# Initial clears on three engines, the parts of batch 0 first, its stacks loaded by halves of the heads

## The diff under test

The clears of the stacks `ks[0]` and `qs[1]` move from VectorE to ScalarE, as a copy with scale 0. VectorE clears `qs[0]` first, then normalises batches 0 and 1 and splits batch 0, and only then clears the other three stacks around the normalising of batch 2. GpSimd clears one of its three `vext` buffers ahead of the first inverse deviation and the other two after the split of batch 0. The row of ones is a tile of 128 partitions x 64 in place of 2 x 4096, with the same number of elements. The stacks of batch 0 are loaded as two halves of the heads, six transfers each, and the scores of heads 0 to 7 wait for the first half alone. TensorE no longer waits for all clears before the maxima of batch 0.

```diff
-        onerow = sb("onerow", [2, H * T], BF16)
+        onerow = sb("onerow", [128, 2 * H * T // 128], BF16)
...
-                sp.dma_start(ks[i][SHIFT:SHIFT + 2, :, :], onerow[:, :].rearrange("p (h n) -> p h n", h=H)).then_inc(ones_in, 16)
+                sp.dma_start(ks[i][SHIFT:SHIFT + 2, :, :], onerow[:, :]).then_inc(ones_in, 16)
...
+            def stack_first():
+
+                sp.wait_ge(parts_out[0], 16)
+                for half in range(2):
+                    heads = slice(half * HALF, (half + 1) * HALF)
+                    for c, n in RUNS:
+                        for dst, first in ((qs, 0), (ks, 6 - n)):
+                            sp.dma_start(dst[0][KD * c:KD * (c + n), heads, :],
+                                         scratch[0, first:first + n, :, heads].rearrange("c d h n -> (c d) h n")).then_inc((first_stacked, stacked[0])[half], 16)
+
...
             for b in range(2):
                 store_parts(0, "A", b)
-                sp.wait_ge(zeroed, 2 * b + 2)
-                stack_heads(0, "A", b)
+                sp.wait_ge(zeroed, b + 1)
+                sp.wait_ge(zeroed_act, b + 1)
+                if b == 0:
+                    stack_first()
+                else:
+                    stack_heads(0, "A", b)
+            sp.wait_ge(first_stacked, 96)
             sp.wait_ge(onerow_set, 1)
-            sp.wait_ge(zeroed, 6)
+            sp.wait_ge(zeroed, 4)
...
-            start((invert_std, "x", 0))
-            for i in range(3):
+            pool.memset(onerow[:, :], 1.0).then_inc(onerow_set, 1)
+            pool.memset(vext[0][:, :], 0.0).then_inc(pool_const, 1)
+            pool.wait_ge(pool_const, 7)
+            pool.memset(vext[0][:, :].rearrange("p (c d) -> p c d", d=VSTEP)[:, :, KD:KD + 1], 1.0).then_inc(pool_const, 1)
+            start((invert_std, "x", 0), (invert_std, "x", 1))
+            pool.wait_ge(split, 3)
+            for i in (1, 2):
                 pool.memset(vext[i][:, :], 0.0).then_inc(pool_const, 1)
-            pool.wait_ge(pool_const, 9)
-            for i in range(3):
+            pool.wait_ge(pool_const, 10)
+            for i in (1, 2):
                 pool.memset(vext[i][:, :].rearrange("p (c d) -> p c d", d=VSTEP)[:, :, KD:KD + 1], 1.0).then_inc(pool_const, 1)
-            start((invert_std, "x", 1))
-            pool.memset(onerow[:, :], 1.0).then_inc(onerow_set, 1)
...
-                if h == 0:
+                if known(i) and i == 0:
+                    if h % HALF == 0:
+                        pe.wait_ge((first_stacked, stacked[0])[h // HALF], 96)
+                elif h == 0:
                     pe.wait_ge(stacked[r], 96 * (turn3(kind, k, off) + 1))
...
-                if slot[0] == "maxima A0":
-                    pe.wait_ge(zeroed, 6)
...
-                    act.wait_ge(pool_const, 12)
+                    act.wait_ge(pool_const, 12 if i else 8)
...
+            for stack in (ks[0], qs[1]):
+                words = stack[:, :, :].bitcast(F32)
+                act.activation(words, ident[:, 0:1].unsqueeze(2).to_broadcast([128, H, T // 2]), ACT.Copy, scale=0.0).then_inc(zeroed_act, 1)
...
-            for b in range(3):
-                if b == 0:
-                    clear(qs[b])
-                norm_x(0, b, 0)
-                norm_x(0, b, 1)
-                if b > 0:
-                    clear(qs[b])
-                norm_x(0, b, 2)
-                if b == 1:
-                    for n in range(3):
-                        split_parts(0, "A", 0, n)
-                clear(ks[b])
+            clear(qs[0])
+            for b in range(2):
+                for part in range(3):
+                    norm_x(0, b, part)
+            for n in range(3):
+                split_parts(0, "A", 0, n)
+            clear(ks[1])
+            for part in range(3):
+                norm_x(0, 2, part)
+            clear(qs[2])
+            clear(ks[2])
```

More of the change, by code:

```diff
@@ L275, in sandwich_kernel @@
         zeroed = sem("zeroed")
+        zeroed_act = sem("zeroed_act")
         ones_in = sem("ones_in")
@@ L287, in sandwich_kernel @@
         stacked = [sem(f"stacked{i}") for i in range(3)]
+        first_stacked = sem("first_stacked")
         v_ps = sem("v_ps")
```

## The computation

```python
x = x + layernorm(attn(layernorm(x)))        # x: 16 batches x 256 tokens x 128, 16 heads of 8
x = x + layernorm(ffn(layernorm(x)))
# attn: q, k, v = x @ Wq.T, x @ Wk.T, x @ Wv.T ; softmax(q k^T / sqrt(128)) v
# ffn: n1 = ln(x)*g+b ; two attention modules over n1 (16 heads of 8), mixed by a softmax of mean(n1) @ rw + rb
#      x = x + mix ; n2 = ln(x)*g+b ; top 2 of 8 experts by mean(n2) ; x + sum_e p_e * gelu(n2 w1[e]) w2[e]
```

## The kernel as it stood

| | |
|---|---|
| median of 3 runs | 929.38 us (928.85 to 929.64) |
| the profiled execution, its own time | 930.2 us |
| its span | 928.2 us |
| granted TensorE clock, mean | 0.983 |
| TensorE (PE) busy | 850.3 us, 92% |
| VectorE (DVE) busy | 720.4 us, 78% |
| ScalarE (ACT) busy | 636.9 us, 69% |
| GpSimd (POOL) busy | 263.8 us, 28% |
| PE busy from 0 to 10, 10 to 20, 20 to 30, 30 to 40 us | 0.93, 5.80, 2.06, 7.74 us |
| first scores of batch 0 | at 29.86 us |
| first shifted scores of batch 0 | at 42.33 us |
| ScalarE's 128x512 passes (parts<-qk) | 640 ns each |

### One profiled run, no edit

The page is one execution under the profiler, slowest core; times in us unless marked ns, Lnnn a source line. Parts: engine busy times, 40 slices in busy tenths (PEclk is TensorE's granted clock), DMA queues, the critical chain, the costliest instruction groups (busy, mean ns, idle before and its releaser), DMA issues.

```text
span 928.2 us, 25189 instructions
## 1 busy us (share of the span) xinstructions
PE 850.3 (92%) x7652; PEld 505.7 (54%) x7652; DVE 720.4 (78%) x1865; ACT 636.9 (69%) x1384; POOL 263.8 (28%) x412
## 2 busy tenths in 40 slices
PE   3587599999999999999999999999999997978995
PEld 2233355555565655565556565655556554534885
DVE  7665687888888888888888878787879795753666
ACT  2257377787778787777777777777777776646651
POOL 5202423232324232333233333323232121100233
PEclk9999799999999999999999999999999999989998
DMA  5522522222222222222222222232323135110011
GB/s 153 104 41 91 104 79 81 72 84 69 81 67 75 75 75 77 70 82 69 85 63 75 74 72 82 64 89 61 93 59 94 42 54 96 34 28 2 12 40 41
DMA packets 56534, 65.18 MB, mean 70 GB/s; under 512 B 5723, under 2 KB 50396, under 8 KB 51868
## 3 DMA queue, kind: packets, MB, share of 16 engines
q1 hardware_dynamic: 54754, 63.74, 26.2%
q10 hardware_dynamic: 1728, 0.79, 0.3%
HBM read 42.69 MB, written 20.97 MB: 69 GB/s over the span
## 4 chain that ended last, share of the span: by engine, by line
PE 77%; DVE 5%; issue 5%; DMA 4%; ACT 4%; POOL 2%; DVEq 1%; ACTq 0%; SPq 0%; POOLq 0%
PE o_ps L718 21%; PE e_ps L700 20%; PE s_ps L690 17%; PE miscY L641 4%; PE miscX L616 3%; DMA ks<-part_scratch 3%; PE miscY L647 3%; ACT probs L817 2%; PE miscX L681 2%; PE miscY L628 2%; DVE rowmax L1038 2%; DMA qs<-shiftrow 1%; PE miscX L672 1%; PE o_ps L774 1%; PE miscX L679 1%
## 5 line engine op out<-in xcount | busy, mean ns | idle before, releaser
L1038 DVE TENSOR_REDUCE rowmax<-s_ps 128x2 f32<-128x512 f32 x768 | 515.3, 685 | 140.3 <-PE s_ps L690 136.2
L817 ACT ACTIVATE probs<-e_ps 128x512 f32<-128x512 f32 x768 | 444.0, 597 | 174.7 <-PE e_ps L700 168.6
L690 PE MATMUL s_ps<-ks,qs 126*128 126x256 bf16 x1536 | 299.0, 276 | 25.0 <-DMA ks<-part_scratch 15.7
L700 PE MATMUL e_ps<-qs,ks 128*128 128x256 bf16 x1536 | 298.4, 276 | 14.0 <-ACT probs L817 7.8
L718 PE MATMUL o_ps<-probs,vext 128*32 128x256 f32 x3072 | 247.6, 395 | 0.1
L700 PEld LDWEIGHTS e_ps<-qs,ks 128*128 128x128 bf16 x1536 | 120.1, 98 | 153.2 <-ACT probs L817 88.5
L690 PEld LDWEIGHTS s_ps<-ks,qs 126*128 126x128 bf16 x1536 | 148.3, 99 | 56.9 <-DVE rowmax L1038 20.9
L718 PEld LDWEIGHTS o_ps<-probs,vext 128*32 128x32 f32 x3072 | 60.8, 108 | 82.5 <-issue 77.5
L357 POOL TENSOR_TENSOR rest<-qk,parts 128x512 f32<-128x512 f32 x46 | 54.1, 1176 | 136.6 <-ACT parts L857 136.6
L365 POOL TENSOR_TENSOR parts<-rest,parts 128x512 bf16<-128x512 f32 x46 | 53.2, 1157 | 3.7
L823 ACT ACTIVATE heads_out<-o_ps 128x256 f32<-128x256 f32 x96 | 36.2, 377 | 17.7 <-PE o_ps L718 14.3
(11 more groups left out here) (127 smaller groups left out, 856.1 us busy)
## 6 DMA issues: line engine op xcount, KB each, us to landing
part_scratch<-parts SPq DMA_DIRECT2D x48, 384.0 KB, 2.7
qs<-part_scratch SPq DMA_DIRECT2D x48, 192.0 KB
ks<-part_scratch SPq DMA_DIRECT2D x48, 192.0 KB
qs<-part_scratch SPq DMA_DIRECT2D x48, 128.0 KB
ks<-part_scratch SPq DMA_DIRECT2D x48, 128.0 KB
qs<-part_scratch SPq DMA_DIRECT2D x48, 64.0 KB
ks<-part_scratch SPq DMA_DIRECT2D x48, 64.0 KB
out<-result SPq DMA_DIRECT2D x16, 128.0 KB, 1.8
```

What stands on the lines that cost most here:

```text
L690: last = pe.matmul(s_ps[h % 2][:, q * T:(q + 1) * T], qs[r][0:SHIFT, h, q * 128:(q + 1) * 128], ks[r][0:SHIFT, h, :], start=True, stop=True)
L700: last = pe.matmul(e_ps[h % 2][:, q * T:(q + 1) * T], ks[r][:, h, q * 128:(q + 1) * 128], qs[r][:, h, :], start=True, stop=True)
L817: act.activation(probs[:, h, :], e_ps[h % 2][:, :], ACT.Exp).then_inc(e_done, 1)
L1038: dve.tensor_reduce(rowmax[:, h // HALF, :, h % HALF:h % HALF + 1], s_ps[h % 2][:, :].rearrange("p (q n) -> p q n", q=QT), AX_X, ALU.max). ...
```

## On the chip

Faster: a run takes 0.67% less time than it did.

The changed kernel took 922.4 us (median of 6 runs, 921.7 to 924.4) against 929.2 us (median of 6, 927.57 to 929.68). The ratio is 0.9933, 95% interval 0.9919 to 0.9947: faster by 0.53% to 0.81%, which is 4.9 to 7.5 us of 929.2.

A forecast was written before the change was run, and what follows sets the result against it. The prediction took one chain through batch 0 to bound the start: 5.4 and 3 us, less store and issue costs, put first scores 8.3 us earlier and summed to 7.9 us. Forecast 921.5 us, range 918.5 to 925.0.

The forecast's parts named there:

- Nothing is throughput-bound in the first 30 us: Up to first scores at 29.86 us: one chain through batch 0, TensorE mostly idle; shortening it moves the whole attention pipeline.
- VectorE's first pass was slow because of GpSimd's clears: First normalise pass, two tiles: 3.11 us beside GpSimd's large clears, 0.63 us later; quiet GpSimd gives about 2.5 us.
- The split of batch 0 waits for ScalarE alone: Batch 0's split: first piece at about 10.7 us, not 13.2; ends near 12.7 instead of 18.07, 5.4 us earlier.
- two reasons given for it: Before batch 0's split: GpSimd quiet, about 2.5 us; key-stack clear (1.76 us) and batch 1's slow pass (2.77 us) moved.
- The store lands 0.5 to 1 us later: Batch 0's store (2.56 us) meets the end of the large input load, costing 0.5 to 1 us more.
- The first half lands 3.5 to 4 us after its last issue: Batch 0's stack load: half the bytes of what took 7.02 us, no queue sharing with batch 1's store; worth 3 us.
- ScalarE's clears are hidden: ScalarE's two clears, 2 to 2.5 us each, fill its 7.02 us idle and end around 7 us, near its first eviction.
- The step that failed: Six more issues of some 0.35 us delay batch 1's store about 2 us; up to 1 us may return at first attention slot.
- The sum of 7.9 us: Whole kernel: total expected gain of 7.9 us, with first scores 8.3 us earlier and up to 1 us possibly returned.
- The way to the slow side: Batches 1 and 2: doubled stack loads delay stacks and shift rows, slots stall longer than gained; about 932 us; slower chance 0.03.

## Afterwards

### Why the prediction was right, and where it missed

**The main cause of the outcome.** The first scores of batch 0 begin at 20.43 us in place of 29.86, 9.43 us earlier. Of these, 7.7 us are left at the tenth shift row at about 130 us, and they reach the end of the steady part at 733 us unchanged (7.67 and 7.68 us). The time fell from 929.2 to 922.4 us. The 9.43 us are two things. The parts of batch 0 are stored at 12.65 us, not 18.15: 5.50 us, of which GpSimd's part (one `vext` clear ahead of the first normalise pass, two behind the split, and the small tile of ones), put alone into the kernel before, gives 5.11 (store at 13.04 us), since VectorE's passes no longer last as long as the GpSimd clear beside them (0.60 us each in place of 3.11 and 2.77); with GpSimd's part put back into the changed kernel the store went out 3.52 us later and the kernel took 924.7 us, 2.3 us more. And the load by halves takes 7.78 us from store to first scores in place of 11.71; with the stacks whole again the first scores came at 24.41 us and the kernel took 926.7 us, 4.3 us more. What is not shown is that GpSimd's part alone shortens the time: put into the kernel before it brought the first scores 4.70 us forward, but the median fell only from 928.7 to 928.5 us, and the ratio of the runs allows anything from no change to 4.3 us.

**Nothing is throughput-bound in the first 30 us, so a shorter chain moves everything behind it: right for the loop, not for the first attention slots.** TensorE is busy for 850 us before and after, and in all seven traces the lead changes by under 0.2 us over 600 us of the loop. But between the first scores and the tenth shift row 1.1 to 1.8 us of the lead were lost, and 4.45 us with VectorE's old order put back.

**VectorE's first pass was slow because of GpSimd's clears, 2.5 us: right.** The measured gain is 2.51 us (3.11 to 0.60), and with GpSimd's part put back the pass took 3.10 us again. The Trainium skill, "SBUF — State Buffer", section "Who interferes with whom", says that a `tensor_scalar` of VectorE can take the port pair that it shares with GpSimd, and that the one that issues first holds the pair for its whole instruction while the other is blocked. The trace agrees: GpSimd's clears started first, and the passes ended within 0.2 us of them, 3.10 us beside 3.05 and 3.49 us beside 3.50. The same section says that a VectorE instruction with at most one SBUF input outside the two-port modes does not contend; the stack clears of 1.76 us bear that out, as they took 1.76 us beside GpSimd's clear of the ones (VectorE 11.70 to 13.46 us, GpSimd from 12.51 us, in the kernel before) and without it.

**The split of batch 0 waits for ScalarE alone and ends near 12.7 us, 5.4 us earlier: right.** It ended at 12.55 us, and the store was issued 5.50 us earlier. Of the two reasons given for it, the old VectorE order was the small one up to the store: with it put back alone the store went out at 13.17 us, 0.52 us later. In the time it counts for more: that kernel took 924.7 us, 2.3 us above the changed one. In its trace TensorE waited 2.15 us for the second shift row, where it waited 1.17, and its products behind that wait took 1.08 us in place of 0.64; that gave away 1.33 us, and a further 1.4 us went up to the tenth shift row for no cause that was found.

**The store lands 0.5 to 1 us later because of the large input load: too much.** From its issue to the first stack issue it took 2.82 us, 0.19 more than before (18.15 to 20.78, 2.63 us). The allowance hardly entered the sum anyway: 5.4 and 3 us less 0.5 to 1 give 7.4 to 7.9 us at the first scores, and not the 8.3 that the prediction had.

**The first half lands 3.5 to 4 us after its last issue: right in kind, a little long.** It took 3.04 us (17.39 to 20.43). With the term above, the first scores came at 20.43 us where 21.5 had been forecast: a gain of 9.43, not 8.3.

**ScalarE's clears are hidden: right.** They took 1.89 us each, a little under the estimate of 2 to 2.5, and ended at 5.87 us, 0.79 us before its first eviction.

**The step that failed: that only up to 1 us is given back, by batch 1's store, held back about 2 us by the doubled issues.** That store goes out 0.44 us earlier without the further issues, not 2, and TensorE does not wait for batch 1's stack. What is given back is 1.75 us (9.43 at the first scores, 7.68 in the steady part), and it begins elsewhere: VectorE's last two stack clears, which the new order puts behind the normalising of batch 2, end at 22.38 us, so the first row maximum starts 1.88 us after the first scores where it took 0.62 us. The prediction had no term for these clears: it did not place them anew against a first row maximum that comes 8 us earlier. The change itself made them later: the third normalise pass ran beside a split step of GpSimd and took 1.34 us in place of 0.63. By these two figures the clears could have ended about 0.7 us sooner; that is an estimate, and no run shows it.

With the two clears on ScalarE the first row maximum came at 21.12 us. How much of the hold lasts is less sure. In that kernel the first shift row came 1.04 us earlier, and 0.6 to 0.7 us were left in the steady part; in the kernel that also had the ones as 2 x 4096 the first row maximum was as early (21.09 us), but the first shift row came at 32.08 us as in the changed kernel, and the steady lead was 7.69 us as in the changed kernel. At the fourth shift row the two led by 8.35 and 8.27 us against 7.90. So the hold is worth about 0.4 us there, a quarter of the 1.75, and between nothing and 0.7 us later.

The rest goes in the first attention slots. From 36.3 to 41 us TensorE's pairs of products took 0.64 us, in place of the 0.39 us of the kernel before: the granted clock was 0.59 between 30 and 40 us (1.00 in the kernel before). The second shift row was issued 7.46 us after the first, in place of 5.29, and the lead at its issue is only 5.76 us. Part of that comes back, because the kernel before waits 2.46 us for the second shift row and runs its products at the slow pace behind the wait (53.07 to 56.4 us), where the changed kernel waits 1.17 us and does not slow down. The first shift row landed at 35.81 us, 3.69 us after its issue, with the ones rows and the next store near it in time, so the first shifted scores lead by 6.42 us only. How the rest divides between clock and transfers was not separated.

**The sum of 7.9 us: met as a lead in the trace (7.7 us), by two misses that cancel, which is luck.** The first scores came 1.1 us earlier than forecast (9.43 against 8.3), and 1.75 us were given back, where the sum counts 0.4 (8.3 less 7.9). The measured times differ by 6.8 us (medians), 4.9 to 7.5 by the interval; the forecast of 921.5 us was 0.9 us below the 922.4 measured and inside its range. Runs of one kernel differ by 2 to 8 us here (927.57 to 929.68 and 926.32 to 933.79 us in two sets of the kernel before). Part of that may lie behind the start: in the last 200 us the leads of these traces move by up to 1.5 us with nothing edited there.

**The way to the slow side, stack loads so late that the slots stall for longer than was gained, did not occur.** The second half was there when TensorE came to it: it has no wait for a stack between heads 7 and 8, only the projection of batch 2 there.

### What to carry to other kernels

Look at what runs on GpSimd beside a VectorE pass that is several times longer than its twin elsewhere in the trace: here moving GpSimd's clears took 2.5 us off one pass and over 2 us off the next, and brought the first store 5.11 of the 5.50 us forward by itself. When a chain is shortened, place the work that was put behind it anew against the time at which its engine is next wanted; the two clears that were moved back here still ran when the first scores came, and held the first row maximum for 1.3 us. A transfer that gates the first of many steps is worth splitting, if the first step needs only a part; here every lead that had reached the tenth shift row came through 600 us of loop within 0.2 us, but up to that row 1.1 to 4.5 us had been lost, so read the lead behind the first slots and not at the first step. One pair of traces can be off by a microsecond or two, so the medians decide: a lead of 3.5 us in one trace stood beside a gain of 0.2 us in the medians.

### What the runs showed of the hardware

- How long the ones rows take, 48 KB in three transfers, depends on the shape of their source. From 2 x 4096 the three issues took 1.99 us, from 128 x 64 between 5.6 and 6.2 us. In the view of transfers from 26 to 38 us (DMA share in tenths and GB/s in 40 slices of 0.3 us) of the changed kernel

```profile
DMA  9966909009900079091821111115999920000239
GB/s 219 273 109 82 191 0 328 0 0 137 191 0 0 0 109 219 0 300 27 164 55 8 27 26 27 26 27 148 277 271 294 288 68 14 0 0 0 82 137 219
DMA packets 1376, 1.30 MB, mean 109 GB/s; under 512 B 488, under 2 KB 1272, under 8 KB 1272
```

  and of the kernel with 2 x 4096

```profile
DMA  8978699069300295191902019999111000006189
GB/s 191 246 109 137 164 219 109 0 55 246 27 0 0 27 191 109 27 300 27 191 0 55 0 61 324 302 316 287 48 43 44 22 0 0 0 0 164 55 219 328
DMA packets 1012, 1.39 MB, mean 116 GB/s; under 512 B 107, under 2 KB 891, under 8 KB 891
```

  the first has a stretch of 1.8 us, from 32.3 us on, at 8 to 27 GB/s with a tenth of the DMA engines' time used. That is about 42 KB, near the size of the ones rows, and the view has 381 packets under 512 B more (488 against 107), near the 3 x 128 rows of the tile. The reshaped tile takes GpSimd 0.16 us to set in place of 3.50. It is not shown that the stretch holds the first shift row, which ScalarE's queue issues and not SyncE's: it landed 3.69 us after its issue in the first kernel, and 3.83 in the second. In two kernels with the tile of 128 x 64 (VectorE's order put back, and the third pair cleared by ScalarE) the first shifted scores were released by the ones rows.
- In the changed kernel a group of four score products took 1.20 or 1.21 us at 23 to 27 us, which is 0.60 us a pair, and a pair took 0.38 or 0.39 us at 50 to 60 us, though the granted clock reads 1.00 in both stretches. So a granted clock of 1.00 did not mean full pace in the first 30 us; the durations had to be read beside it.
